# Batch norm statistics in one pass about the first group's mean, in the three batch norm layers of a four-layer graph network

## The chip, the cores and the metric

The kernel runs on one core of a Trainium2 chip. The metric is the device time of one execution in microseconds (us). Engines are called by name: TensorE (PE in the rows, its weight loads PEld), VectorE (DVE), ScalarE (ACT), GpSimd (POOL) and SyncE (SP).

## What is computed

Four graph layers follow one another on 3,125 nodes of 64 features and 100,000 edges. Layers 0, 1 and 3 end with a batch norm over all nodes, and each layer ends with a residual sum and a layer norm over the 64 features. For the change only this matters, with `out` the layer's node sums:

```
mean = out.mean(axis=0);  var = out.var(axis=0)          # over the 3,125 nodes
out  = (out - mean) * rsqrt(var + 1e-5) * gamma + beta   # layers 0, 1, 3
x    = layernorm(x + out)                                # layer 0: x + gelu(out + x)
```

Layer 2 has no batch norm and is not touched.

## The kernel before

Each layer runs as phases with a barrier of all engines between them: a projection, an edge phase of hundreds of microseconds (gathers, scans over edges sorted by target), and a closing phase, `finish_layer(layer)`, in which node sums become the layer's output. The change lies in `finish_layer` alone.

The 3,125 nodes lie on 125 partitions (`N`), 25 columns each (`K` = 25), 64 features a column: one whole tile such as `Y` is 125 x 1600. The 25 columns are worked off in groups, `MERGES`: in layers 0 and 3 five groups of four columns and a last one of five, in layer 1 six groups of four and a last one of a single column. `LAST` is the number of the last group.

- GpSimd gathers each node's last scan row, column by column, into `GN`. `rows_in[g]` tells VectorE that a group has arrived; `GC` holds carries between partitions.
- VectorE runs `merge(g)`: it joins `GN` and `GC` (in layers 0 and 1 with factors for which `arguments(g)` prepares exponents and ScalarE's `merge_factors(g)` takes the exponentials). In layers 0 and 3 the last operation of `merge(g)` writes `Y` and counts up `y_ready`.
- In layer 1 the merged rows go through a projection: TensorE transposes a group's columns (line 1712), ScalarE copies them to `AT` (`take_turned`), TensorE multiplies by `WO_T` into `PO` (line 1719), and VectorE's `take_projected(g)` adds the residual into `Y` (line 1900) and counts up `y_ready`.
- TensorE's `column_sums(g)` sums `Y` over nodes by matmuls with a tile of ones, one column (64 wide) at a time, 25 in all, into the bank `PB` (line 1700). It follows one group behind the projection in layer 1.
- After the last group the statistics are finished in two passes. VectorE turns `PB` into the mean (line 1953) and subtracts it from `Y` in four parts (`BN_PARTS`, line 1955); ScalarE squares each part into `SQ` (line 1780); TensorE sums the squares in matmuls up to 512 wide into `PV` (line 1729). VectorE reduces `PV` (line 1959), forms the variance (1961), ScalarE takes its root (1782), VectorE inverts it (1964), and scaling, residual and layer norm follow (lines 1965 to 1979).

All float32 matmuls appear in the trace as two records each, each with its own weight load. Every engine works its own instructions strictly in the order of the code. An instruction that waits therefore holds up all that stand behind it on that engine. `Steps` (`st`) makes VectorE wait for its own earlier results.

## Time and profile before

| | us |
|---|---|
| median of three runs | 5994.63 |
| lowest and highest of them | 5991.22 and 5998.03 |
| the profiled execution's own time | 5976.61 |
| its span in the trace | 5974.8 |

Positions in the trace are microseconds from the start of the span. The closing phases of layers 0, 1 and 3 lie at about 1506 to 1579, 3335 to 3420 and 5898 to the end of the span.

### The profile page before, as it was taken

The numbers are of one execution on the slowest core, as the hardware profiler recorded it, in microseconds if no ns is written. First come the engines' busy times: TensorE is split into PE (matmuls) and PEld (weight loads), VectorE is DVE, ScalarE is ACT, GpSimd is POOL, SyncE is SP. The second block draws the span as 40 slices with busy tenths as digits, with TensorE's granted clock in tenths as the row PEclk, the third lists the DMA queues.
The fourth block names the chain that finished last, engine by engine and source line by source line (L and its number), as shares of the span: only waits on it lengthen the run. The fifth ranks groups of instructions, "written<-read, shape, count | busy, mean of one in ns | idle before, by whom it ended". The sixth has DMA issues, their size and how long they took to land. (4 is left out here: it accounts for less than half of the span.)

```text
span 5974.8 us, 49069 instructions
## 1 busy us (share of the span) xinstructions
PE 2715.4 (45%) x12353; PEld 2189.7 (37%) x12353; DVE 3550.8 (59%) x5306; ACT 1957.4 (33%) x3175; POOL 3812.8 (64%) x3569
## 2 busy tenths in 40 slices
PE   1555555556299999999999510000000610000001
PEld 0333333333188888888888410000000410000000
DVE  4666665656489999999999635555555522222223
ACT  0455545545134444444444222222222311111111
POOL 5555555555477777777777356666666067777774
PEclk8888787878599999999999655555555855555555
DMA  7565555655378888888888323333332631111111
GB/s 278 192 204 193 197 190 197 202 185 197 111 295 313 311 312 313 317 315 314 311 311 314 86 80 97 98 93 101 95 99 78 285 111 52 50 48 48 50 48 38
DMA packets 393537, 1064.66 MB, mean 178 GB/s; under 512 B 140390, under 2 KB 163490, under 8 KB 352228
## 3 DMA queue, kind: packets, MB, share of 16 engines
q1 hardware_dynamic: 229156, 753.21, 33.8%
q0 software_dynamic: 107840, 167.64, 10.4%
q10 hardware_dynamic: 56448, 142.93, 7.0%
q14 instruction: 78, 0.64, 0.0%
q8 instruction: 15, 0.25, 0.0%
HBM read 671.77 MB, written 391.75 MB: 178 GB/s over the span
## 5 line engine op out<-in xcount | busy, mean ns | idle before, releaser
L1361 PE MATMUL COLS<-CF,XF 128*128 128x256 f32 x6272 | 1485.2, 379 | 5.6 <-DVE XF L1469 5.6
L1361 PEld LDWEIGHTS COLS<-CF,XF 128*128 128x128 f32 x6272 | 1134.5, 190 | 129.8 <-DVE XF L1469 6.0
L777 POOL DMA_INDIRECT G<-xl_tab,IDX_src x784 | 761.1, 971 | 599.3 <-issue 424.6
L777 POOL DMA_INDIRECT G<-rel_tab,IDX_rel x784 | 804.0, 1026 | 408.3 <-issue 267.3
L893 ACT ACTIVATE OUT<-SC 128x576 f32<-128x576 f32 (+3 forms) x392 | 573.5, 1463 | 1492.2 <-issue 786.1
L1688 PE MATMUL CP<-IDENT,LROW 128*68 128x128 f32 (+1 forms) x12 | 3.4, 422 | 2232.9 <-DVE SM L1809 1139.2
L777 POOL DMA_INDIRECT G<-kv_tab,IDX_src x784 | 741.5, 946 | 354.1 <-issue 281.4
L1328 POOL DMA_INDIRECT G<-x_tab,SRC x784 | 773.9, 987 | 236.2 <-issue 214.4
L1688 PEld LDWEIGHTS CP<-IDENT,LROW 128*68 128x68 f32 (+1 forms) x12 | 1.5, 157 | 2234.3 <-DVE SM L1809 1140.3
L830 DVE TENSOR_TENSOR MSG<-G,EW 128x512 f32<-128x512 f32 x98 | 100.0, 1020 | 816.4 <-DMA G<-rel_tab,IDX_rel 807.3
L1000 PE MATMUL WK<-B2R,ONER 128*128 128x512 f32 x392 | 250.3, 638 | 575.3 <-ACT WKV L1051 475.3
L1003 PE MATMUL WK<-W,HT 128*128 128x256 f32 x1568 | 487.6, 441 | 0.0
L1469 DVE TENSOR_TENSOR XF<-XT,SHB 128x4096 f32<-128x4096 f32 x98 | 432.6, 4414 | 0.0
L1003 PEld LDWEIGHTS WK<-W,HT 128*128 128x128 f32 x1568 | 357.6, 228 | 64.9
L1364 PE MATMUL COLS<-CF_HI,X 128*128 128x256 f32 x784 | 366.9, 468 | 0.0
L1000 PEld LDWEIGHTS WK<-B2R,ONER 128*128 128x128 f32 x392 | 87.3, 223 | 700.9 <-issue 601.3
L837 DVE TENSOR_TENSOR_SCAN SC<-DEC,MSG 128x612 f32<-128x612 f32 (+1 forms) x196 | 272.6, 1391 | 115.5 <-DMA GS<-dst_shifted,AT_SEG 89.2
L1313 POOL TENSOR_TENSOR MSG<-RW,EX 128x1024 f32<-128x1024 f32 x98 | 280.8, 2865 | 62.1 <-issue 38.5
L1303 POOL TENSOR_TENSOR LAST<-LAST,X 128x1024 f32<-128x1024 f32 x98 | 232.3, 2371 | 114.7 <-ACT X L1389 114.7
L1051 ACT ACTIVATE WKV<-WK 128x1024 f32<-128x1024 f32 x196 | 199.4, 1017 | 300.8 <-remote 196.2
L821 DVE TENSOR_TENSOR TURNS<-G,EX 128x512 f32<-128x512 f32 x98 | 102.0, 1040 | 284.8 <-ACT DEC L867 263.0
L1498 DVE SCALAR_TENSOR_TENSOR Q<-Q,SAME_HERE 128x128 f32<-128x128 f32 x783 | 264.3, 338 | 1.7 <-DMA Q<-spread_q 1.1
(262 smaller groups left out, 5722.9 us busy)
## 6 DMA issues: line engine op xcount, KB each, us to landing
SHB<-ea9t SPq DMA_DIRECT2D x196, 1024.0 KB
wkv_tab<-WKV SPq DMA_DIRECT2D x98, 1024.0 KB
WKV<-wkv_tab SPq DMA_DIRECT2D x98, 1024.0 KB
scan<-OUT ACTq DMA_DIRECT2D x196, 288.0 KB
scan<-OUT ACTq DMA_DIRECT2D x98, 576.0 KB
rel_tab<-YS SPq DMA_DIRECT2D x25, 2048.0 KB
RAW<-spread SPq DMA_DIRECT2D x196, 256.0 KB
spread_q<-ZQ SPq DMA_DIRECT2D x98, 512.0 KB
```

Source lines behind the costliest of these rows:

```text
L777: pool.indirect_dma_start(out=self.G[g][b][:, c, :], out_offset=None, in_=tab, in_offset=bass.IndirectOffsetOnAxis(ap=self.IDX[which][b][: ...
L837: nc.vector.tensor_tensor_scan(flat(SC[b][:, 0:R, :]), flat(self.DEC[b][:, :, :]), flat(self.MSG[:, :, :]), 0.0, ALU.mult, ALU.add)\
L893: nc.scalar.activation(self.OUT[b][:, :, 0:WD], SC[b][:, 0:WD, 1:1 + C].rearrange("p r j -> p j r"), ACT.Copy).then_inc(self.copied_out, 1)
L1000: nc.tensor.matmul(WK[:, 512 * i:512 * i + 512], ONER[:, :], B2R[:, :, :].rearrange("p a n -> p (a n)"), start=True, stop=False)
L1003: last = nc.tensor.matmul(WK[:, 512 * i + 256 * a:512 * i + 256 * a + 256], HT[b][:, a, cc * P:(cc + 1) * P], W2[:, :], start=False, stop= ...
L1303: nc.gpsimd.tensor_tensor(LAST[:, :], LAST[:, :], X4[b][:, :].bitcast(F32), ALU.subtract).then_inc(low, 1)
L1313: nc.gpsimd.tensor_tensor(e.MSG[:, 0:128, 1:1 + C].rearrange("p (h c) j -> p h c j", c=CH), RW[b][:, :, 128:256].rearrange("p j (h c) -> p ...
L1328: pool.indirect_dma_start(out=e.G[0][b][:, col, :], out_offset=None, in_=x1_tab, in_offset=bass.IndirectOffsetOnAxis(ap=SRC[:, at:at + 1], ...
L1361: nc.tensor.matmul(acc, XF[b][:, k, edges_], CF[:, k, :], start=(k == 0), stop=False)
L1364: nc.tensor.matmul(acc, X4[b][:, edges_], CF_HI[:, :], start=False, stop=False)
L1469: nc.vector.tensor_tensor(XF[b][:, 0:4, :], XT[:, :].unsqueeze(1).to_broadcast([P, 4, C * P]), SHB[b][:, 0:4, :], ALU.mult).then_inc(made, 1)
L1498: nc.vector.scalar_tensor_tensor(out=Q[b][:, j, :], in0=row, scalar=SAME_HERE[b][:, j:j + 1], in1=Q[b][:, j, :], op0=ALU.mult, op1=ALU.add)\
```

## The change

In each batch norm layer the mean of the first group alone (4 columns, 500 nodes) is formed as soon as that group's `Y` stands (`first_mean`, into the free bank `CP`). All groups are shifted by it, and the sums of the shifted values and of their squares are taken group by group. At the end the variance is the mean square less the square of the mean of the shifted values, and this mean is subtracted from `Y`. How the shift reaches `Y` differs by layer:

- layer 0: groups 0 and 1 are shifted by VectorE (`shift`), later groups get `bias - first mean` in place of the bias in `merge`'s last operation, so without a further one;
- layer 1: groups 0 and 1 are shifted by VectorE; for groups 2 to 6 TensorE adds, behind each column's projection and into the same place of `PO`, a matmul of one row of ones with the negated mean;
- layer 3: VectorE shifts every group.

```diff
-                BN_PARTS = [(0, 8), (K - 1, K), (8, 16), (16, K - 1)]
...
+                        def first_mean():
+                            pe.wait_ge(y_ready, 1)
+                            for k in range(4):
+                                last = nc.tensor.matmul(CP[0][:, 0:64], ONES[N, :], Y[N, k, :], start=(k == 0),
+                                                        stop=(k == 3))
+                            last.then_inc(bn_first, 1)
+
                         def column_sums(g):
                             k0, m = MERGES[g]
-                            pe.wait_ge(y_ready, g + 1)
+                            if layer == 1 and g >= 2:
+                                pe.wait_ge(y_ready, g + 1)
+                            else:
+                                pe.wait_ge(shifted, g + 1)
                             for k in range(k0, k0 + m):
                                 last = nc.tensor.matmul(PB[:, 0:64], ONES[N, :], Y[N, k, :], start=(k == 0),
                                                         stop=(k == K - 1))
...
+                            pe.wait_ge(squared, g + 1)
+                            for a in range(k0, k0 + m, 4):
+                                b = min(a + 4, k0 + m)
+                                last = nc.tensor.matmul(PV[:, 0:(b - a) * 64], ONES[N, :],
+                                                        SQ[N, a:b, :].rearrange("p k f -> p (k f)"),
+                                                        start=(a == 0), stop=(b == K))
...
+                                less_mean = layer == 1 and g >= 2
+                                if less_mean:
+                                    pe.wait_ge(mean_known, 1)
                                 for c in range(m):
                                     last = nc.tensor.matmul(PO[g % 2][N, c * 64:c * 64 + 64],
                                                             AT[0:FE, (k0 + c) * P:(k0 + c) * P + NP], weights,
-                                                            start=True, stop=True)
+                                                            start=True, stop=not less_mean)
+                                    if less_mean:
+                                        last = nc.tensor.matmul(PO[g % 2][N, c * 64:c * 64 + 64], ONES[0:1, N],
+                                                                SM[0:1, 0, :], start=False, stop=True)
                                 last.then_inc(agg_mm, 1)
-                            if batch_norm and g >= 1:
-                                column_sums(g - 1)
+                            if batch_norm and g == 1:
+                                first_mean()
+                            if batch_norm and g >= 3:
+                                for j in range(0 if g == 3 else g - 2, g - 1):
+                                    column_sums(j)
                         if batch_norm:
+                            column_sums(LAST - 1)
                             column_sums(LAST)
-                            for part, (k0, k1) in enumerate(BN_PARTS):
-                                pe.wait_ge(squared, part + 1)
-                                last = nc.tensor.matmul(PV[:, 0:(k1 - k0) * 64], ONES[N, :],
...
+                        def squares(g):
+                            k0, m = MERGES[g]
+                            if layer == 1 and g >= 2:
+                                act.wait_ge(y_ready, g + 1)
+                            else:
+                                act.wait_ge(shifted, g + 1)
+                            nc.scalar.activation(SQ[N, k0:k0 + m, :], Y[N, k0:k0 + m, :], ACT.Square).then_inc(squared, 1)
...
+                            if layer == 0 and g >= 2:
+                                tt(Y[N, ks, :], GN[N, ks, 0:64], over_nodes(SM[:, 0, :])[:, ks, :], ALU.add)\
+                                    .then_inc(shifted, 1)
+                                return
...
+                        def shift(g):
+                            k0, m = MERGES[g]
+                            if g == 0:
+                                v.wait_ge(bn_first, 1)
+                                st.then(nv.tensor_scalar(SM[:, 1, :], CP[0][:, 0:64], 1.0 / (4 * NP), None, ALU.mult))
...
+                            v.wait_ge(y_ready, g + 1)
+                            tt(Y[N, k0:k0 + m, :], Y[N, k0:k0 + m, :], over_nodes(SM[:, 1, :])[:, k0:k0 + m, :],
+                               ALU.subtract).then_inc(shifted, 1)
+                            st.wait()
...
                             v.wait_ge(bn_sum, 2)
-                            st.then(nv.tensor_reduce(SM[:, 6, :], PV[:, :].rearrange("p (k f) -> p f k", f=64), AX.X,
-                                                     ALU.add))
-                            nv.tensor_scalar(SM[:, 3, :], SM[:, 6, :], 1.0 / NODES, 1e-5, ALU.mult, ALU.add)\
-                                .then_inc(bn_var, 1)
+                            st.do(nv.tensor_scalar(SM[:, 2, :], PB[:, 0:64], 1.0 / NODES, None, ALU.mult))
+                            st.do(nv.tensor_reduce(SM[:, 6, :], PV[:, 0:256].rearrange("p (k f) -> p f k", f=64), AX.X,
+                                                   ALU.add))
+                            st.wait()
+                            st.then(tt(SM[:, 1, :], SM[:, 2, :], SM[:, 2, :], ALU.mult))
+                            st.then(nv.scalar_tensor_tensor(out=SM[:, 3, :], in0=SM[:, 6, :], scalar=1.0 / NODES,
+                                                            in1=SM[:, 1, :], op0=ALU.mult, op1=ALU.subtract))
+                            nv.tensor_scalar(SM[:, 3, :], SM[:, 3, :], 0.0, 1e-5, ALU.max, ALU.add).then_inc(bn_var, 1)
+                            for a, b in halves(0, K):
+                                st.do(tt(Y[N, a:b, :], Y[N, a:b, :], over_nodes(SM[:, 2, :])[:, a:b, :], ALU.subtract))
+                            st.wait()
                             v.wait_ge(bn_sd, 1)
```

The first place at which the order matters is TensorE in layer 1. Before, this is what stands there for the groups 4 and 5 and the end (`TP` is the transposed group, `PO` the projection, `PB` and `PV` the two sums):

```order
L1712 MATMUL TP_2<-IDENT,GN 128x125 x4
L1719 MATMUL PO_4<-WO_T,AT 125x64 x4
L1700 MATMUL PB<-Y,ONES 128x64 x4
L1712 MATMUL TP_2<-IDENT,GN 128x125
L1719 MATMUL PO_4<-WO_T,AT 125x64
L1700 MATMUL PB<-Y,ONES 128x64 x5
L1729 MATMUL PV<-SQ,ONES 128x512
L1729 MATMUL PV<-SQ,ONES 128x64
L1729 MATMUL PV<-SQ,ONES 128x512 x2
```

After the change this is what TensorE does for group 4 of layer 1, from its transposes to those of group 5:

```order
L1731 MATMUL TP_2<-IDENT,GN 128x125 x4
L1741 MATMUL PO_4<-WO_T,AT 125x64
L1745 MATMUL PO_4<-SM,ONES 125x64
L1741 MATMUL PO_4<-WO_T,AT 125x64
L1745 MATMUL PO_4<-SM,ONES 125x64
L1741 MATMUL PO_4<-WO_T,AT 125x64
L1745 MATMUL PO_4<-SM,ONES 125x64
L1741 MATMUL PO_4<-WO_T,AT 125x64
L1745 MATMUL PO_4<-SM,ONES 125x64
L1711 MATMUL PB<-Y,ONES 128x64 x4
L1718 MATMUL PV<-SQ,ONES 128x256
L1731 MATMUL TP_2<-IDENT,GN 128x125
```

Between two groups' transposes stand four correction matmuls (line 1745) and one sum of squares (line 1718) more than before, and the sums taken there belong to the group two places back.

The second place is ScalarE in layer 0, where the last exponentials (`GN`, `GC` with four or five columns) and the squares of before stand so:

```order
L1744 ACTIVATE GN<-GN 125x4x4
L1744 ACTIVATE GC<-GC 125x4x4
L1744 ACTIVATE GN<-GN 125x5x4
L1744 ACTIVATE GC<-GC 125x5x4
L1780 ACTIVATE SQ<-Y 125x512
L1780 ACTIVATE SQ<-Y 125x64
L1780 ACTIVATE SQ<-Y 125x512 x2
```

With the change the same stretch of ScalarE reads:

```order
L1767 ACTIVATE GN<-GN 125x4x4
L1767 ACTIVATE GC<-GC 125x4x4
L1791 ACTIVATE SQ<-Y 125x256
L1767 ACTIVATE GN<-GN 125x5x4
L1767 ACTIVATE GC<-GC 125x5x4
L1791 ACTIVATE SQ<-Y 125x256 x2
L1791 ACTIVATE SQ<-Y 125x320
```

The squares of groups 3, 4 and 5 stand behind the exponentials of the last group, those of group 2 ahead of them.

The third place is VectorE at the end of layer 0, from the last group's `Y` to the inverse of the deviation; the piece of the difference is the same in the other two layers but for its first row:

```order
-L1953 TENSOR_SCALAR SM<-PB 128x64
-L1955 TENSOR_TENSOR Y<-Y,SM 125x512
-L1955 TENSOR_TENSOR Y<-Y,SM 125x64
-L1955 TENSOR_TENSOR Y<-Y,SM 125x512 x2
-L1959 TENSOR_REDUCE SM<-PV 128x64
-L1961 TENSOR_SCALAR SM<-SM 128x64
-L1964 RECIPROCAL SM<-SM 128x64
```

```order
+L2016 TENSOR_SCALAR SM<-PB 128x64
+L2017 TENSOR_REDUCE SM<-PV 128x64
+L2020 TENSOR_TENSOR SM<-SM 128x64
+L2021 SCALAR_TENSOR_TENSOR SM<-SM 128x64
+L2023 TENSOR_SCALAR SM<-SM 128x64
+L2025 TENSOR_TENSOR Y<-Y,SM 125x832
+L2025 TENSOR_TENSOR Y<-Y,SM 125x768
+L2028 RECIPROCAL SM<-SM 128x64
```

The subtraction of the mean has moved from ahead of the squares to behind the variance, and two short operations have been added.

## Rows read from the trace of the kernel before

**Rows 1.** Windows over the three closing phases: start and end, then columns as headed

```profile
core 0 of [0], span 5974.8 us
core 0: us, PE busy (x) PEld busy (x) DVE busy (x) ACT busy (x) POOL busy (x), PEclk, DMA share, GB/s
1506.00:1579.00 73.00, 19.15 (x63) 14.05 (x63) 42.73 (x129) 12.10 (x26) 25.63 (x26) 0.52 0.20 51
3335.00:3420.00 85.00, 37.47 (x144) 29.53 (x145) 52.18 (x161) 12.27 (x32) 26.17 (x26) 0.52 0.31 66
5898.00:5967.00 69.00, 19.09 (x63) 13.97 (x63) 31.50 (x64) 7.14 (x11) 25.39 (x26) 0.52 0.11 27
```

**Rows 2.** Timeline of VectorE, end of layer 3: start, duration, operation, idle time before

```profile
5937.38 0.49 DVE L1879 TENSOR_TENSOR GN<-GN,GC 125x320 f32<-125x320 f32 x1 [3.94 <-DMA GN<-scan,END_AT]
...
5939.31 0.49 DVE L1893 SCALAR_TENSOR_TENSOR Y<-Y,KEEP 125x320 f32<-125x320 f32 x1 [0.38 <-DVE Y L1890]
...
5944.06 2.03 DVE L1955 TENSOR_TENSOR Y<-Y,SM 125x512 f32<-125x512 f32 x4
5951.35 0.69 DVE L1959 TENSOR_REDUCE SM<-PV 128x64 f32<-128x512 f32 x1 [5.26 <-PE PV L1729]
5952.08 0.20 DVE L1961 TENSOR_SCALAR SM<-SM 128x64 f32<-128x64 f32 x1
5952.60 0.55 DVE L1964 RECIPROCAL SM<-SM 128x64 f32<-128x64 f32 x1 [0.32 <-ACT SM L1782]
```

**Rows 3.** Timeline of TensorE, end of layer 3

```profile
5940.73 2.40 PE L1700 MATMUL PB<-Y,ONES 125*128 125x64 f32 x10 [4.33 <-DVE Y L1893]
5945.47 5.78 PE L1729 MATMUL PV<-SQ,ONES 125*128 125x512 f32 x8 [2.35 <-ACT SQ L1780]
```

**Rows 4.** Timeline of ScalarE, end of layer 3

```profile
5944.79 1.97 ACT L1780 ACTIVATE SQ<-Y 125x512 f32<-125x512 f32 x4 [42.85 <-DVE Y L1955]
```

**Rows 5.** Timeline of VectorE, layer 0

```profile
1537.52 0.18 DVE L1851 TENSOR_TENSOR MX<-GN,GC 125x16 f32<-125x16 f32 x1 [0.73 <-DMA GN<-scan,END_AT]
...
1544.69 0.43 DVE L1890 TENSOR_TENSOR Y<-GN,VEC 125x256 f32<-125x256 f32 x1 [0.25 <-DVE GN L1879]
...
1551.70 0.49 DVE L1890 TENSOR_TENSOR Y<-GN,VEC 125x320 f32<-125x320 f32 x1
...
1563.27 0.55 DVE L1964 RECIPROCAL SM<-SM 128x64 f32<-128x64 f32 x1 [0.32 <-ACT SM L1782]
```

**Rows 6.** Timeline of ScalarE, layer 0

```profile
1548.54 0.22 ACT L1744 ACTIVATE GN<-GN 125x20 f32<-125x20 f32 x1 [10.07 <-DVE GC L1853]
```

**Rows 7.** Timeline of TensorE, end of layer 0

```profile
1552.25 2.40 PE L1700 MATMUL PB<-Y,ONES 125*128 125x64 f32 x10 [2.23 <-DVE Y L1890]
1556.35 5.57 PE L1729 MATMUL PV<-SQ,ONES 125*128 125x512 f32 x8 [1.71 <-ACT SQ L1780]
```

**Rows 8.** Timeline of TensorE, layer 1

```profile
3374.01 1.94 PE L1719 MATMUL PO<-WO_T,AT 128*125 128x64 f32 x8 [0.68 <-ACT AT L1750]
3375.75 1.92 PE L1700 MATMUL PB<-Y,ONES 125*128 125x64 f32 x8
3377.46 1.04 PE L1712 MATMUL TP<-IDENT,GN 125*128 125x125 f32 x4
3379.18 1.94 PE L1719 MATMUL PO<-WO_T,AT 128*125 128x64 f32 x8 [0.68 <-ACT AT L1750]
...
3392.96 0.41 PE L1712 MATMUL TP<-IDENT,GN 125*128 125x125 f32 x1
3393.74 0.68 PE L1719 MATMUL PO<-WO_T,AT 128*125 128x64 f32 x2 [0.37 <-ACT AT L1750]
```

**Rows 9.** Timeline of VectorE, layer 1

```profile
3372.10 0.42 DVE L1900 TENSOR_TENSOR Y<-PO,KEEP 125x256 f32<-125x256 f32 x1
...
3404.28 0.69 DVE L1959 TENSOR_REDUCE SM<-PV 128x64 f32<-128x512 f32 x1 [5.40 <-PE PV L1729]
...
3405.52 0.55 DVE L1964 RECIPROCAL SM<-SM 128x64 f32<-128x64 f32 x1 [0.32 <-ACT SM L1782]
```

**Rows 10.** Line 1719, layers 1 and 2: duration ns least/median/most, first and last start

```profile
L1719 PE MATMUL PO<-WO_T,AT x50: 415/417/471, 3361.9 to 3394.0; 128*125 128x64 f32 x50
L1719 PE MATMUL PO<-W,AT x50: 412/413/468, 4610.7 to 4652.0; 64*125 64x64 f32 x50
```

**Rows 11.** Windows in layer 1 and, next two, in narrow matmuls of a later projection

```profile
3375.00:3394.00 19.00, 16.59 (x75) 15.14 (x75) 12.28 (x43) 2.71 (x8) 0.00 (x0) 0.50 0.00 0
3436.30:3438.30 2.00, 2.00 (x12) 2.00 (x11) 0.26 (x1) 0.00 (x0) 1.57 (x2) 1.00 0.12 40
3439.00:3441.00 2.00, 2.00 (x11) 2.00 (x10) 1.97 (x2) 0.00 (x0) 1.46 (x2) 0.50 0.49 150
```

More of the change, by code:

```diff
@@ L1701, in column_sums @@
                                                         stop=(k == K - 1))
-                            if k == K - 1:
+                            if g == LAST:
+                                last.then_inc(bn_sum, 1)
+                            pe.wait_ge(squared, g + 1)
[4 more added lines that the diff above has]
+                                                        start=(a == 0), stop=(b == K))
+                            if g == LAST:
                                 last.then_inc(bn_sum, 1)
@@ L1766, in _ @@
                                 take_turned(g - 1)
+                            if batch_norm and g >= 3:
+                                for j in range(0 if g == 3 else g - 2, g - 1):
+                                    squares(j)
                             if layer == 2:
@@ L1777, in _ @@
                         if batch_norm:
-                            for part, (a, b) in enumerate(BN_PARTS):
-                                act.wait_ge(centred, part + 1)
-                                nc.scalar.activation(SQ[N, a:b, :], Y[N, a:b, :], ACT.Square).then_inc(squared, 1)
+                            squares(LAST - 1)
+                            squares(LAST)
                             act.wait_ge(bn_var, 1)
@@ L1901, in take_projected @@
                                to_add[N, k0:k0 + m, :], ALU.add).then_inc(y_ready, 1)
+                        def shift(g):
[3 more added lines that the diff above has]
+                                st.then(nv.tensor_scalar(SM[:, 1, :], CP[0][:, 0:64], 1.0 / (4 * NP), None, ALU.mult))
+                                if layer == 0:
+                                    st.do(tt(SM[:, 0, :], vec("bias0"), SM[:, 1, :], ALU.subtract))
+                                if layer == 1:
+                                    nv.tensor_scalar(SM[:, 0, :], SM[:, 1, :], -1.0, None, ALU.mult)\
+                                        .then_inc(mean_known, 1)
+                            v.wait_ge(y_ready, g + 1)
+                            tt(Y[N, k0:k0 + m, :], Y[N, k0:k0 + m, :], over_nodes(SM[:, 1, :])[:, k0:k0 + m, :],
+                               ALU.subtract).then_inc(shifted, 1)
+                            st.wait()
                         def layer_norm(turn, k0, k1):
@@ L1943, in _ @@
                                 take_projected(g - 1)
+                            if layer == 1 and g == 2:
+                                for j in range(2):
+                                    shift(j)
+                            if layer in (0, 3) and g >= 1:
+                                for j in (range(2) if g == 1 else [g] if layer == 3 else []):
+                                    shift(j)
                             if layer == 2 and g == 4:
@@ L1951, in _ @@
                         if batch_norm:
-                            v.wait_ge(bn_sum, 1)
-                            st.then(nv.tensor_scalar(SM[:, 2, :], PB[:, 0:64], 1.0 / NODES, None, ALU.mult))
-                            for a, b in BN_PARTS:
-                                tt(Y[N, a:b, :], Y[N, a:b, :], over_nodes(SM[:, 2, :])[:, a:b, :], ALU.subtract)\
-                                    .then_inc(centred, 1)
-                            v.wait_ge(centred, len(BN_PARTS))
-                            v.wait_ge(bn_sum, 2)
-                            st.then(nv.tensor_reduce(SM[:, 6, :], PV[:, :].rearrange("p (k f) -> p f k", f=64), AX.X,
-                                                     ALU.add))
-                            nv.tensor_scalar(SM[:, 3, :], SM[:, 6, :], 1.0 / NODES, 1e-5, ALU.mult, ALU.add)\
-                                .then_inc(bn_var, 1)
+                            if layer == 1:
+                                v.wait_ge(shifted, 2)
+                                v.wait_ge(y_ready, LAST + 1)
+                            else:
+                                v.wait_ge(shifted, LAST + 1)
+                            v.wait_ge(bn_sum, 2)
+                            st.do(nv.tensor_scalar(SM[:, 2, :], PB[:, 0:64], 1.0 / NODES, None, ALU.mult))
[9 more added lines that the diff above has]
+                            st.wait()
                             v.wait_ge(bn_sd, 1)
```

7 lines of the change are left out of this document (3 added, 4 removed).

## The prediction

> **What bounds the kernel now.** I read the windows over the closing phases first, then the timelines of VectorE, TensorE and ScalarE in each. The three phases that change are 73, 85 and 69 us long [rows 1], 227 us of a span of 5974.8, and a barrier ends each: whatever a phase gains or loses is gained or lost whole. In each the reader should look for what runs last.
>
> Layer 3 is the plain case. VectorE waits 3.94 us for gathered rows ahead of the last group [rows 2], so groups arrive at GpSimd's pace and all else has time. The last `Y` stands at 5939.31 + 0.49 = 5939.80 [rows 2]; TensorE starts on it at 5940.73, 0.93 later [rows 3]. Then everything goes in turn: the last column sums, the subtraction (2.03 us for all of `Y`), the squares, and 5.78 us of squares' sums [rows 2 to 4]; the inverse starts at 5952.60, 12.80 us after `Y`. This tail is what the change attacks.
>
> Layer 0 has the same tail: `Y` at 1551.70 + 0.49 = 1552.19, the inverse at 1563.27, 11.08 us [rows 5]. Here VectorE rarely waits for rows (0.73 us at 1537.52 [rows 5]).
>
> Layer 1 differs. From 3374.01 TensorE goes round without a rest but the 0.68 us in which ScalarE copies the transposes [rows 8]: four transposes and the copy take 3379.18 - 3377.46 = 1.72 us, projection 1.74, column sums 1.71, together 5.17 a group. In 19 us it is busy for 16.59, VectorE for 12.28 [rows 11]. TensorE sets the pace of layer 1, and the change gives it more to do.
>
> **Prices on TensorE.** A 64 wide float32 matmul is two records; eight records take 3377.46 - 3375.75 = 1.71 us, 0.214 each [rows 8], so 0.43 a matmul, though each record is shown as some 0.42 long [rows 10]: they overlap. The sums of squares, six records 512 wide and two 64 wide, take 5.57 us [rows 7], so (5.57 - 0.43) / 6 = 0.86 a wide record. A 256 wide record, not in this stage, I put at half, 0.43, hence 0.86 for four columns' squares; the sum over a layer is the same 5.57 as before, only earlier. Bounds: 0.214 (a narrow record) and 0.54 (half a wide one plus half a narrow one).
>
> The correction matmul has one row of weights, which no row shows. Its result is 64 wide like the projection's. Projections with 64 rows of weights (layer 2) last 413 ns, those with 128 rows 417 [rows 10]: rows of weights don't count. So I take 0.214 a record, with 17 corrections of two records 7.3 us. Bounds: 0, if they slip wholly under their neighbours, and 0.417 a record, if the switch of weights lets nothing overlap, 14.2 us.
>
> The Trainium skill (TensorE: Matmul & The Clock Gate, LDWEIGHTS) has a load cost its columns over 1.2 GHz whatever the rows: an estimate of 0.104 us for 125 columns. That agrees with the equal 413 and 417 ns, but not with the pace of 0.214; by 0.104 the corrections would cost 3.5 us and the total end 3.7 lower.
>
> **The tail after the last sum.** Before, the inverse starts 1.25 us after the reduction of `PV` does (5951.35 to 5952.60 [rows 2]). After, there stand: the scaling of `PB` (overlapped by the reduction but for some 0.1), a reduction of 256 instead of 512 elements (I take 0.42, between 0.20 of a short operation and 0.69 of the old one [rows 2]), three short operations at 0.20 and a gap of 0.04 each, 0.7, then the subtraction of the whole of `Y`, 2.03 [rows 2], under which the root is hidden. 0.1 + 0.42 + 0.7 + 2.05 = 3.3, so 2.05 us more than before. The subtraction isn't removed; it changes place.
>
> **Layer 3, -4.6 us.** The added shift of each group but the last (0.42 to 0.49) fits into VectorE's waits of which 3.94 is the last [rows 2]; without them each group would cost 0.5. The last one is on the path: 5939.80, a hop of VectorE to itself, shift 0.49, a hop to TensorE. Such a hop took 0.93 [rows 3], and 0.06 in layer 0 (1552.19 to 1552.25 [rows 5, 7]). With one of each: 5941.3. Last sums: ten records, 2.14, and squares 0.86 + 0.43: 5944.7. The squares of the last group (about 0.44: 1.97 us for five times as many [rows 4]) lie under the column sums. Inverse at 5948.0 instead of 5952.60: -4.6, bounds -3.7 (both hops slow) and -5.5 (both fast).
>
> **Layer 0, -3.3 us.** At group 1 VectorE gains two short operations and two shifts, 2 x 0.2 + 2 x 0.43 + gaps, 1.3 us, of which the 0.73 us wait for rows swallows some; the rest, 0.55, makes the last `Y` stand at 1552.75. Later groups shift for nothing, since the bias is replaced. But TensorE now waits in order for squares, and ScalarE takes group 3's squares only behind the exponentials of group 5 (no table load stands between them in the order). These came at 1548.54 [rows 6], now 1549.1, while group 3's `Y` stood at 1544.69 + 0.43 = 1545.12 [rows 5]. Two exponentials and a square later, 1549.9, TensorE goes on: squares' sum to 1550.7, group 4 (1.71 + 0.86) to 1553.3, group 5 (2.14 + 1.29) to 1556.7. Inverse at 1560.0 instead of 1563.27: -3.3, bounds -1.5 (the whole 1.3 arrives, and wide records at 0.54) and -4.3.
>
> **Layer 1, +9.0 us.** `first_mean` (1.71) sits where group 0's column sums did, in a rest. `mean_known` comes from VectorE behind `take_projected(1)` (3372.10 + 0.42 [rows 9]) and two short operations, about 3373.0, ahead of the projection at 3374.01. From there TensorE has: group 2's projection with corrections 3.42, a wait of about 0.6 for VectorE (its four added operations cost it 1.5); three full rounds of transposes and copy (1.72), doubled projection (3.42): 15.4; the last single column, 0.78 + 0.85; six groups' sums at 1.71 + 0.86: 15.4; the last column's 0.86. Sum 37.3, so 3411.3 instead of 3404.28 [rows 9]: +7.0. Of it 7.3 are the corrections; all else that left the tail returns as work TensorE does anyway. With the longer tail the inverse starts at 3414.5 instead of 3405.52: +9.0. Bounds: 1.7 with corrections at 0, 15.9 at 0.417.
>
> **Sum.** -4.6 - 3.3 + 9.0 = +1.1 us on 5976.61, the profiled execution's own time, which is 18 below the median shown; the same +1.1 on the median gives **5995.7**. With layer 1 between 1.7 and 15.9 the sum lies between -6.2 and +8.0; the other bounds add about 2 either way: 5987 to 6006. What a measurement of this kernel can tell from no change, 0.2%, is 12 us.
>
> **Rivals.**
>
> - *TensorE has room in layer 1.* Corrections slip under other work: -6.2, 5988. For: records are shown twice as long as their pace. Against: the pace is the same over all narrow matmuls [rows 8]. 0.10.
> - *TensorE's clock rises in layer 1*, since it rests less. The granted clock there is 0.50, the lower of the two levels (1.2 and 2.4 GHz) [rows 11]. A narrow stream kept its pace at either level, 12 and 11 records in 2 us at 1.00 and 0.50 [rows 11], so only the six 256 wide sums would halve: -2.6, 5993. The skill's page on TensorE (Part 1) has sustained activity release the throttle; the rows speak against it here, with 16.59 of 19 us busy at 0.50. 0.05.
> - *Corrections dear*, near 0.417 a record: +8.0, 6003. 0.09. *No gain in layers 0 and 3*, because new hops and squares that wait fill the tail: +9, 6004. 0.04.
> - *Slower.* The switch between 128 rows and one row of weights stalls TensorE: with another 11 us over 34 records, from 0.54 a record on, it passes 12 us: 6008 and more. No row of 64 wide records comes near. 0.07.
> - *Faster.* Layer 1 is not held by TensorE and gains like layer 3: -12.5, 5982. Against it stands its unbroken round [rows 8]. 0.05.
>
> **How the numbers follow.** The forecast itself, layer 1 paying for the others within -4 to +6, has 0.60. No change within 0.2% holds it and the first four rivals: 0.88; faster 0.05, slower 0.07. The range 5987 to 6006 leaves out only the last two.
>
> **What would show it.** Layer 3: `PV` done before 5946, the inverse 4 to 5 us earlier. Layer 0: TensorE waiting for ScalarE's square of group 3. Layer 1: rounds of some 7.7 to 8 us from group 3 on, TensorE with no wait but for the copies, the correction records at 0.214; the inverse 9 us later. Wrong I'd be by the correction's price above all, by a pace in layer 1 that VectorE sets, or if VectorE's waits on itself in layer 0, such as the 0.25 at 1544.69 [rows 5], grow or go.

## The result and the profile after

The change makes the kernel slower by 0.22%: 6006.98 us against 5994.37 (medians of 23 runs each), ratio 1.0022, 95% interval 1.0014 to 1.0031, which is 8 to 19 us. The forecast was 5995.7, no change; the range ended at 6006.

The profiled execution after took 5998.4 us (span 5996.6). The edge phases between the changed places vary by several us from one execution to the next, so I compare the stages themselves: microseconds from the first transposes of the carries (line 1688 before, 1689 after; they start at 1507.82, 3336.02 and 5898.76 before, at 1514.86, 3339.94 and 5920.59 after) to the start of the inverse (line 1964 before, 2028 after), and to the end of the last operation that makes or shifts `Y`.

| | before: last `Y`, inverse | after: last `Y`, inverse | difference of the inverse | forecast |
|---|---|---|---|---|
| layer 0 | 44.37, 55.45 | 46.69, 54.05 | -1.40 | -3.3 |
| layer 1 | 58.66, 69.50 | 75.66, 84.85 | +15.35 | +9.0 |
| layer 3 | 41.04, 53.84 | 46.79, 53.80 | -0.04 | -4.6 |
| sum | | | +13.9 | +1.1 |

The sum of the stages, +13.9, lies in the measured 8 to 19. All three terms came out dearer than forecast: of the 12.8 us between +1.1 and +13.9, 6.35 are layer 1's, 4.56 layer 3's and 1.90 layer 0's.

TensorE in layer 1 after, against [rows 8] (timeline: start, duration, operation, idle time before it and what ended it):

```profile
3377.82 0.68 PE L1741 MATMUL PO<-WO_T,AT 128*125 128x64 f32 x2 [0.68 <-ACT AT L1773]
3378.43 0.68 PE L1745 MATMUL PO<-SM,ONES 1*125 1x64 f32 x2
3379.04 0.68 PE L1741 MATMUL PO<-WO_T,AT 128*125 128x64 f32 x2
...
3394.64 1.04 PE L1731 MATMUL TP<-IDENT,GN 125*128 125x125 f32 x4
...
3403.96 1.04 PE L1731 MATMUL TP<-IDENT,GN 125*128 125x125 f32 x4
...
3419.60 1.17 PE L1718 MATMUL PV<-SQ,ONES 125*128 125x256 f32 x2
3420.56 0.53 PE L1711 MATMUL PB<-Y,ONES 125*128 125x64 f32 x2
```

A projection and its correction follow each other 0.61 us apart, 1.22 a column where the projection alone took 0.43 [rows 8]. That is 0.79 more on 17 columns, 13.4 us, where 7.3 was put. A round takes 9.32 us (3394.64 to 3403.96) instead of 5.17. Two 256 wide records take 0.96 (3419.60 to 3420.56), 0.48 each, against 0.43 put and 0.54 as the bound. Windows over the middle of layer 1, columns as in [rows 1], against [rows 11]:

```profile
3381.00:3400.00 19.00, 17.64 (x62) 14.42 (x62) 8.23 (x26) 2.13 (x6) 0.00 (x0) 0.50 0.00 0
```

TensorE is busy for 17.64 of 19 us at a granted clock of 0.50, VectorE for only 8.23: TensorE still sets the pace.

VectorE at the end of layer 3 after, against [rows 2]:

```profile
5946.41 0.43 DVE L1922 TENSOR_TENSOR GN<-GN,HAS 125x256 f32<-125x256 f32 x1 [3.57 <-DMA IDX_rel<-relidx]
5947.11 0.42 DVE L1927 TENSOR_TENSOR Y<-GN,VEC 125x256 f32<-125x256 f32 x1 [0.28 <-DVE GN L1922]
5948.51 0.42 DVE L1930 SCALAR_TENSOR_TENSOR Y<-Y,KEEP 125x256 f32<-125x256 f32 x1 [0.97 <-issue]
5949.21 0.42 DVE L1951 TENSOR_TENSOR Y<-Y,SM 125x256 f32<-125x256 f32 x1 [0.28 <-DVE Y L1930]
...
5952.71 0.42 DVE L1922 TENSOR_TENSOR GN<-GN,HAS 125x256 f32<-125x256 f32 x1 [2.74 <-DMA IDX_rel<-relidx]
...
5959.71 0.42 DVE L1922 TENSOR_TENSOR GN<-GN,HAS 125x256 f32<-125x256 f32 x1 [2.74 <-DMA IDX_rel<-relidx]
...
5966.89 0.49 DVE L1951 TENSOR_TENSOR Y<-Y,SM 125x320 f32<-125x320 f32 x1
5971.25 0.22 DVE L2016 TENSOR_SCALAR SM<-PB 128x64 f32<-128x64 f32 x1 [3.87 <-PE PV L1718]
...
5974.39 0.55 DVE L2028 RECIPROCAL SM<-SM 128x64 f32<-128x64 f32 x1
```

The tail did shrink: from the last shift's end (5967.38) to the inverse it takes 7.01 us, where 12.80 passed behind the last `Y` before. But the last shift ends at 46.79 of the stage instead of the forecast 42.5 or so (before, `Y` at 41.04), although GpSimd's last gather ended at 36.87 (37.07 before). The reader should look at the starts: 5946.41, 5947.11, 5948.51, 5949.21, 5952.71 lie whole multiples of 0.70 us apart. A group takes 7.00 us (5952.71 to 5959.71). I call this the slow stretch. Before it is there too, but milder: of a group's four operations only the last one waits, and these last ones start 4.90, 5.60 and 6.30 us apart, again whole multiples of 0.70 (the fourth is the one at 5939.31 [rows 2]):

```profile
5922.51 0.42 DVE L1893 SCALAR_TENSOR_TENSOR Y<-Y,KEEP 125x256 f32<-125x256 f32 x1 [0.58 <-DVE Y L1890]
...
5927.41 0.43 DVE L1893 SCALAR_TENSOR_TENSOR Y<-Y,KEEP 125x256 f32<-125x256 f32 x1 [0.23 <-DVE Y L1890]
...
5933.01 0.42 DVE L1893 SCALAR_TENSOR_TENSOR Y<-Y,KEEP 125x256 f32<-125x256 f32 x1 [0.51 <-DVE Y L1890]
```

The others follow each other 0.46 us apart, so a group stayed under the 5.0 us in which GpSimd gathers four columns. After, four of a group's five operations wait. Why the stretch is harder after than before, the traces don't show. One packet of the queue that carries instructions falls just ahead of it (DMA queues of the run after in the 2 us from 5941 on: packets, MB, share of 16 engines):

```profile
q14 instruction: 1, 0.01, 1.3%
```

Layer 0 after, TensorE and ScalarE around the last group, against [rows 6, 7]:

```profile
1557.90 0.22 ACT L1767 ACTIVATE GN<-GN 125x20 f32<-125x20 f32 x1 [6.21 <-DVE GC L1886]
1558.13 0.71 ACT L1791 ACTIVATE SQ<-Y 125x256 f32<-125x256 f32 x2
```

```profile
1558.58 1.22 PE L1718 MATMUL PV<-SQ,ONES 125*128 125x256 f32 x2 [2.10 <-ACT SQ L1791]
```

TensorE waits 2.10 us for group 3's square, which stands behind the last exponentials as forecast. These come at 1557.90 - 1514.86 = 43.0 of the stage; before it was 1548.54 - 1507.82 = 40.7 [rows 6].

### The profile page after: what moved, and what is told of

Read it like the earlier page. It is cut to its first block and busy times, and to the rows that moved or that the text cites. A ratio compares the mean times of both kernels' runs of the same rounds, so it can differ in the third digit from the quotient of the medians.

```text
span 5996.6 us, 49256 instructions
## 1 busy us (share of the span) xinstructions
PE 2725.9 (45%) x12429; PEld 2206.0 (37%) x12429; DVE 3557.0 (59%) x5321; ACT 1957.9 (33%) x3182; POOL 3816.8 (64%) x3569
## 3 DMA queue, kind: packets, MB, share of 16 engines
q0 software_dynamic: 107840, 167.64, 10.4%
```

## Experiments

Each ratio is to the kernel before, run in the same session; its median lay between 5991 and 6059 us there. Runs without a ratio were executed once, and only their trace is read.

### The price of a correction in layer 1

**All 128 rows of weights in the correction.** The same corrections, with 128 rows of ones and a 128th of the mean in each.

```diff
-    last = nc.tensor.matmul(PO[g % 2][N, c * 64:c * 64 + 64], ONES[0:1, N], SM[0:1, 0, :], start=False, stop=True)
+    last = nc.tensor.matmul(PO[g % 2][N, c * 64:c * 64 + 64], ONES[:, N], SM[:, 0, :], start=False, stop=True)
```

> The changed kernel with the 17 corrections of layer 1 made by 128 rows of ones against the mean over 128, instead of one row: same count, same width, same place in PO directly behind the projection. In the changed kernel a projection and its correction start 0.61 us apart each, 1.22 a column, and layer 1 takes 84.85 us from the carries' transposes to the inverse, against 69.50 before. Theory A (TensorE loses time each time the number of weight rows changes, 128 to 1 and back): projection and correction at 0.43 each, 0.85 a column, layer 1 shorter by 17 x 0.37 = 6.2 us, 78.6. Theory B (accumulating at once onto what was just written stalls): 0.61 stays and so do 84.85 us.

Measured: inverse of layer 1 at 78.89, 5.96 earlier than after; ratio 1.0024 (1.0012 to 1.0036). The records:

```profile
3457.53 0.68 PE L1741 MATMUL PO<-WO_T,AT 128*125 128x64 f32 x2 [0.68 <-ACT AT L1773]
3458.01 0.62 PE L1745 MATMUL PO<-SM,ONES 128*125 128x64 f32 x2
3458.43 0.62 PE L1741 MATMUL PO<-WO_T,AT 128*125 128x64 f32 x2
```

Now 0.42 apart, the price of [rows 8]. So the second write into the same place costs nothing of its own; the change from 128 rows of weights to one, and back, costs 0.19 us each time. In the run after, the record behind a change starts 0.35 us after the one ahead of it and the next one 0.27 later, as the second of a fresh stream does, instead of 0.21 each. That holds in both directions, and the two records of a one-row matmul are no further apart than the two of the projection next to it, so it is the change that costs and not the one row. From 128 to 125 rows, from a projection to the column sums of [rows 8], the step stays at 0.21.

The Trainium skill (TensorE: Matmul & The Clock Gate, Part 3) has a weight load overlap a running matmul only where it goes to other rows of the array. By that rule nothing should change here, since row 0 is taken by every one of these loads; the runs differ all the same, and none here shows loads to other rows.

**One wide correction.** One 256 wide matmul ahead of a group's projections, in the time in which TensorE waits for the copy.

```diff
+    nc.tensor.matmul(PO[g % 2][N, 0:m * 64], ONES[0:1, N], SM[0:1, 0, :].unsqueeze(1).to_broadcast([1, m, 64]),
+                     start=True, stop=False)
     pe.wait_ge(agg_c, g + 1)
...
-    start=True, stop=not less_mean)
+    start=not less_mean, stop=not less_mean or c == m - 1)
```

> The changed kernel with one correction for a whole group of layer 1, one row of ones against the negated mean repeated for each column (256 wide), placed ahead of the projections and ahead of the wait for ScalarE's copy. Theory A (change of row count): two changes a group instead of eight, projections at 0.43 again, the wide matmul of 0.86 partly in the 0.68 us wait: a round shorter by 2.6 to 3.2 us, layer 1 by 11 to 13 to 72 to 74 us. Theory B (accumulating at once): projections now follow on what another matmul has just written, the first at least stalls, but the others less; also shorter, by 9 to 12. If corrections did not matter: 84.85 stays.

Measured: 75.02, the last `Y` at 66.02; ratio 1.0015 (1.0005 to 1.0026). Of the 15.35 us, 9.83 are gone. What stays is mostly no longer the corrections': TensorE now waits 2.57 and 1.23 us for VectorE's merges ahead of the transposes of groups 2 and 3.

**No correction on TensorE.** VectorE shifts the residual `KEEP` for the groups 2 to 6 once, 1.29 us, and the projections stand alone again.

```diff
-    nv.tensor_scalar(SM[:, 0, :], SM[:, 1, :], -1.0, None, ALU.mult).then_inc(mean_known, 1)
+    st.do(tt(KEEP[N, 8:K, :], KEEP[N, 8:K, :], over_nodes(SM[:, 1, :])[:, 8:K, :], ALU.subtract))
```

> The changed kernel without any correction on TensorE: in layer 1 VectorE subtracts the first group's mean once from the residual (KEEP, columns 8 to 24) that take_projected adds for groups 2 to 6, about 1.3 us of VectorE at group 2. Theory (corrections and what they do to the projections are the whole loss of layer 1): rounds of TensorE fall from 9.3 to 6.0 us, layer 1 to about 71.5 us, 13.4 less than changed and 2 more than before; whole kernel within 6 us of before. Rival (the order of the sums of squares within TensorE's stream costs of itself): layer 1 stays above 76.

Measured: 74.30; ratio 1.0018 (1.0006 to 1.0030). The corrections' removal gives 10.55 us, 2.9 less than their price. TensorE and VectorE in that run show where it went:

```profile
3457.18 1.09 PE L1730 MATMUL TP<-IDENT,GN 125*128 125x125 f32 x4 [2.73 <-DVE GN L1905]
```

```profile
3451.18 1.29 DVE L1941 TENSOR_TENSOR KEEP<-KEEP,SM 125x1088 f32<-125x1088 f32 x1
3456.43 0.69 DVE L1905 TENSOR_TENSOR GN<-GN,GC 125x512 f32<-125x512 f32 x1
```

The shift of `KEEP` stands ahead of group 3's merge on VectorE, and TensorE waits 2.73 us for that merge.

The ratios of these three runs overlap that of the change, so the whole kernel doesn't tell them apart from it: what each edit saves is read in the stage of one trace alone.

**Layer 1 as before the change**, layers 0 and 3 with it: the old code stands again where `one_pass` is false.

```diff
+                one_pass = layer in (0, 3)
...
-                            if batch_norm and g == 1:
+                            if one_pass and g == 1:
                                 first_mean()
...
+                            if batch_norm and not one_pass and g >= 1:
+                                column_sums(g - 1)
```

> Layers 0 and 3 as in the changed kernel, layer 1 as before (two passes, no shift). Theory (layer 1 alone makes the kernel slower): layer 1 at 69.5 us again, layers 0 and 3 at -1.4 and between 0 and -4.6 us against before; the kernel faster than before by 1 to 6 us. Rival (layers 0 or 3 lose too, through added waits of VectorE on itself while rows are gathered): not faster than before, and layer 3's last Y stands over 45 us behind the carries' transposes as in the changed kernel (46.3), not 41.0 as before.

Measured: stages 54.00, 68.63, 53.91, together -2.3 against before; ratio 0.9995 (0.9985 to 1.0006). The slowdown is layer 1's; and layers 0 and 3 alone gain nothing that can be measured.

### The slow stretch in layer 3

**40 and 112 memsets of one element each on VectorE, ahead of its wait for the carries**, where it idles for 9.5 us after.

```diff
     st.do(tt(ADD[N, :, :], X[N, :, :], over_nodes(vec(f"beta{layer}")), ALU.add))
+    if layer == 3:
+        for i in range(112):
+            st.do(nv.memset(RES[N, i // 64, i % 64:i % 64 + 1], 0.0))
```

> The changed kernel with 40 one-element memsets added to VectorE in layer 3, ahead of its wait for the carries, where it idles for 9 us. In the changed kernel VectorE's results of groups 2 to 4 of layer 3 reach the next instruction only on a grid of 0.70 us, a group takes 7.0 us, and the last Y stands 46.2 to 46.9 us behind the carries' transposes (41.0 before). The grid begins where a packet of instructions is fetched in the middle of the gathers (5941.9 in the changed kernel's trace, 5918.7 before). Theory C (the fetch among the gathers starts it): 40 instructions earlier the fetch falls ahead of the second half of the gathers, the grid is gone or ends early, last Y at 40 to 42 us, inverse at 47 to 49. Rival D (the gathers alone, or the added waits of VectorE on itself): fetch or not, last Y stays at 46 to 47 and the inverse at 53 to 54.

> As the one with 40, but 112 memsets: the next fetch then comes 16 instructions behind its place in the changed kernel if a packet holds 128, so a group or two later. Theory C: groups run without the grid until then, and with it after: last Y between 41.5 and 46 us, and the begin of the grid beside the fetched packet again. Rival D: grid from group 2 on as in the changed kernel, last Y at 46 to 47.

Measured: the packet came earlier, 4.4 and 4.7 us behind the transposes instead of 21; the inverse at 69.35 and 71.08, far later than any theory had it. VectorE in the run with 112:

```profile
5934.44 0.09 DVE L1878 MEMSET RES<- 125x1 f32 x5
5936.00 0.06 DVE L1878 MEMSET RES<- 125x1 f32 x1 [1.47 <-issue]
5937.41 0.06 DVE L1878 MEMSET RES<- 125x1 f32 x1 [1.35 <-issue]
...
5972.39 1.83 DVE L1878 MEMSET RES<- 125x1 f32 x75 [0.62 <-issue]
```

Five memsets ran at once, the next 32 took 36 us, the last 75 took 1.83. A memset of one element waits for nothing; in the slow stretch the starts step by 0.70, 1.40 or 2.10 us all the same, now and then with two memsets in one step. A second packet, at 5984.34 of this run, brings no stretch: VectorE's groups go on in steps of 0.46 us.

**The residual shifted once in layer 3**, instead of a shift for each group: one operation less a group.

```diff
+    if layer == 3:
+        st.do(tt(KEEP[N, 8:K, :], KEEP[N, 8:K, :], over_nodes(SM[:, 1, :])[:, 8:K, :], ALU.subtract))
...
-    for j in (range(2) if g == 1 else [g] if layer == 3 else []):
+    for j in range(2) if g == 1 else []:
```

> The changed kernel with layer 3 shifted by another way: VectorE subtracts the first group's mean once from the residual (KEEP, columns 8 to 24, 1.3 us) that the last operation of merge adds, so groups 2 to 5 have no operation more than before. If each hop of VectorE to itself costs 0.70 or 1.40 us on the grid whatever starts it, a group falls from 7.0 to 5.6 or 6.3 us and last Y to 42 to 44 us behind the carries' transposes; if the grid is only an effect of the fetch, the fetch moves by a few instructions and the same holds. If the delay of layer 3 has nothing to do with the added operation: 46 to 47.

Measured: a group takes 5.60 us instead of 7.00, and the last `Y` comes at 45.20, not at the 42 to 44 expected, and the inverse at 53.77. So the shift costs 1.40 us a group, but with as many operations a group as before, and one shift of `KEEP` of 1.29 us, the last `Y` is still 4.2 us later than before: most of the delay is the stretch itself, not the operation added. TensorE was held by the same stretch:

```profile
5985.26 0.48 PE L1711 MATMUL PB<-Y,ONES 125*128 125x64 f32 x1 [2.24 <-DVE Y L1930]
5987.34 0.26 PE L1711 MATMUL PB<-Y,ONES 125*128 125x64 f32 x1 [1.60 <-issue]
5988.03 1.54 PE L1711 MATMUL PB<-Y,ONES 125*128 125x64 f32 x6 [0.43 <-issue]
```

Column sums that need no new result have 1.60 and 0.43 us between them, and their starts at 5987.34 and 5988.03 are those of VectorE's two last operations on `Y` to the hundredth. So the stretch isn't VectorE's alone.

**The 112 memsets timed**, in six executions instead of one.

> The same kernel as the one with 112 one-element memsets on VectorE ahead of the carry wait of layer 3, now timed. Its trace had the inverse of layer 3 at 71.1 us, 17.3 us later than the changed kernel. Theory E, VectorE's slow stretch during the gathers is there in every execution: ratio to before 1.0022 (the changed kernel's) + 17.3/5995 = 1.0051 (1.0040 to 1.0062). Rival F, the stretch comes with the recording of a trace and unrecorded executions don't have it: the memsets hide in the 9 us carry wait, ratio 1.0022 or, since the changed kernel's layer 3 too would be faster unrecorded, the same 1.0012 to 1.0031.

Measured: 1.0055 (1.0040 to 1.0069), against 1.0022 of the change. The 20 us between the two ratios are about what the memsets cost in the trace (16.6 us in this run's, 17.3 in the last), so the stretch is no accident of one execution. A span and a granted clock were recorded for each of the six, so these runs can't show an execution without any recording.

**64 and 100 memsets at the very start of layer 3's closing phase**, ahead of VectorE's first copy.

```diff
+    if layer == 3:
+        for i in range(64):
+            st.do(nv.memset(RES[N, i // 64, i % 64:i % 64 + 1], 0.0))
     for g in range(groups):
         last = SC[1][:, :, C:C + 1].rearrange("p r j -> p (r j)")
```

> The changed kernel with 64 one-element memsets on VectorE at the very start of layer 3's closing phase, ahead of all its other work there, so that the instruction packet of the phase is fetched ahead of the carries' transposes or, where it is fetched later, at another place than 21.3 us behind them. Theory G, the slow stretch follows from a fetch inside the phase: with the fetch at or ahead of the start and no other until the gathers end, VectorE's steps of the merges are 0.46 us apart throughout, the last shift ends at 41 to 42.5 us behind the transposes, and the inverse comes at 48 to 49.5. Rival H, the stretch follows from where in the code VectorE is, or from the gathers, whatever was fetched when: last shift at 46 to 47, inverse at 53 to 54, as in the changed kernel.

> As the run with 64 memsets at the phase's start, with 100: the fetch moves by 36 instructions more. Theory G: where the packet is fetched ahead of the gathers and none within them, inverse at 48 to 49.5; where another packet falls into the gathers, the stretch begins there and the inverse comes between 49 and 54. Rival H: 53 to 54 again.

Measured: inverse at 45.83 and 46.24. VectorE in the run with 64:

```profile
5944.09 0.65 DVE L1830 MEMSET RES<- 125x1 f32 x22 [13.03 <-PEq L1194]
5949.46 0.06 DVE L1830 MEMSET RES<- 125x1 f32 x1 [4.72 <-issue]
...
5958.56 0.80 DVE L1830 MEMSET RES<- 125x1 f32 x32 [0.64 <-issue]
...
5989.81 0.42 DVE L1915 TENSOR_TENSOR GN<-GN,GC 125x256 f32<-125x256 f32 x1 [2.84 <-DMA GN<-scan,END_AT]
5990.27 0.42 DVE L1925 TENSOR_TENSOR GN<-GN,HAS 125x256 f32<-125x256 f32 x1
...
5998.23 0.49 DVE L1954 TENSOR_TENSOR Y<-Y,SM 125x320 f32<-125x320 f32 x1
6005.73 0.55 DVE L2031 RECIPROCAL SM<-SM 128x64 f32<-128x64 f32 x1
```

The stretch now falls on the memsets, from 5944.74 to 5958.56, with its packet at 5945.9. The phase behind it has none: steps 0.46 us apart while GpSimd gathers, the last shift at 38.82, the inverse 8.0 us earlier than after. Not all of this is VectorE's: GpSimd's last gather ends at 34.56 of the stage (34.69 with 100 memsets), 2.3 us earlier than after. The stretch is paid ahead instead, 13.8 us; the one execution took 6029.97 us (before: 5992.4), which alone proves nothing.

**64 memsets ahead of the barrier**, at the end of layer 3's edge phase, where VectorE stands idle for 13 us and no gather is in flight.

```diff
     chunks(v, step)
+    for i in range(64):
+        nc.vector.memset(PAD[:, i:i + 1], 0.0).then_inc(padded, 1)
```

> The changed kernel with 64 one-element memsets on VectorE at the end of layer 3's edge phase, ahead of the barrier at which VectorE stands idle for 13 us and while GpSimd gathers nothing. Theory G (the slow stretch needs both an instruction packet fetched there and gathers of GpSimd in flight): the 64 memsets run without stalls in about 2 us, no packet is fetched from the phase's first to its last gather, VectorE's steps of the merges are 0.46 us apart, last shift at 38 to 40 us behind the transposes, inverse at 45 to 47 (53.8 in the changed kernel), and the phase starts no later behind the barrier. Rival I (the stretch belongs to the code behind a barrier, and memsets only absorb it where they stand behind that barrier): the 64 memsets change nothing in the phase, inverse at 53 to 54.

Measured: the phase as hoped for, inverse at 46.13, 7.7 us earlier than after. Some 2 of these are GpSimd's: its last gather ends at 34.97, since it sends the carries 5.98 us behind the transposes instead of 9.17. Its pause ahead of them shrank; why, no run shows. GpSimd after, then here:

```profile
5929.76 1.02 POOL L1661 DMA_INDIRECT carry<-CROW,CARRY_AT  x1 [4.32 <-remote]
6014.15 1.74 POOL L1664 DMA_INDIRECT carry<-CROW,CARRY_AT  x1 [1.12 <-issue]
```

But the memsets did not run in 2 us; VectorE, and then the windows over that stretch:

```profile
5984.07 0.42 DVE L1233 MEMSET PAD<- 128x1 f32 x19
5984.99 0.06 DVE L1233 MEMSET PAD<- 128x1 f32 x1 [0.50 <-issue]
5987.09 0.06 DVE L1233 MEMSET PAD<- 128x1 f32 x1 [2.04 <-issue]
...
6005.99 0.66 DVE L1233 MEMSET PAD<- 128x1 f32 x26 [0.64 <-issue]
6007.59 0.22 DVE L1833 COPY LROW<-SC 128x64 f32<-128x64 f32 x1 [0.94 <-PEq L117]
```

```profile
5984.00:6007.00 23.00, 0.00 (x0) 0.00 (x0) 2.16 (x65) 1.11 (x1) 0.00 (x0) 0.50 0.03 12
```

In these 23 us TensorE and GpSimd do nothing, one store moves, and still the memsets stand from 5984.99 to 6005.99, 21 us, with an instruction packet between 5985 and 5986. Gathers are not needed for the stretch; that half of the theory has fallen. And the stretch now holds up the barrier: 23.6 us from the edge phase's last scan to the first copy, 13.0 after.

### A combined kernel

Without corrections, with `KEEP` shifted once in layers 1 and 3 (in layer 1 behind group 3's merge), column sums 256 wide like those of the squares, and half of the last subtraction done while TensorE sums the last squares:

```diff
-    for k in range(k0, k0 + m):
-        last = nc.tensor.matmul(PB[:, 0:64], ONES[N, :], Y[N, k, :], start=(k == 0), stop=(k == K - 1))
+    for a in range(k0, k0 + m, 4):
+        b = min(a + 4, k0 + m)
+        last = nc.tensor.matmul(PB[:, 0:(b - a) * 64], ONES[N, :], Y[N, a:b, :].rearrange("p k f -> p (k f)"),
+                                start=(a == 0), stop=(b == K))
...
+    v.wait_ge(squared, LAST + 1)
+    st.do(tt(Y[N, a0:b0, :], Y[N, a0:b0, :], over_nodes(SM[:, 2, :])[:, a0:b0, :], ALU.subtract))
     v.wait_ge(bn_sum, 2)
```

> All that the runs point to at once: no corrections on TensorE, the residual shifted once in layers 1 and 3 (in layer 1 behind merge of group 3, so that TensorE's transposes don't wait for it), the column sums 256 wide like those of the squares (0.86 instead of 1.71 for a group), and half of the last subtraction while TensorE still sums the last squares. From the changed kernel: layer 1 at 64 to 67 us (84.85 changed, 69.5 before), layer 0 at 51.5 to 53 (54.05, 55.45), layer 3 at 48 to 51 (53.8, 53.8): 8 to 14 us less than before, 20 to 27 less than the changed kernel, ratio to before 0.9975 to 0.9990. If TensorE's column sums don't fall with the width, layer 1 stays above 68 and the whole within 5 us of before.

Measured: 51.72, 61.90, 50.51, together -14.7 us in the stages; ratio 0.9984 (0.9971 to 0.9998). The interval lies below 1 and below that of the change (1.0014 to 1.0031): it beats both kernels. In layer 1 TensorE's granted clock rose while groups were still worked off. After, it stayed at 0.50 throughout that phase; before, it rose only behind the last group (0.61 from 3400 to 3406). Windows, columns as in [rows 1]:

```profile
3366.00:3376.00 10.00, 6.87 (x25) 5.73 (x25) 8.82 (x25) 2.12 (x8) 0.00 (x0) 0.51 0.01 2
3376.00:3386.00 10.00, 7.90 (x49) 6.44 (x47) 6.27 (x25) 4.09 (x10) 0.00 (x0) 1.00 0.00 0
```

In the run without corrections, with column sums 64 wide, it stayed at 0.50 too. Which of this kernel's changes raised it, no run shows.

**With 64 memsets ahead of layer 3's barrier, and ahead of layer 0's too.** The edit is that of the run before, in the edge phases of layer 3 and of layers 0 and 3.

> The combined kernel (ratio 0.9984) with the same 64 memsets ahead of layer 3's barrier. Theory G: the inverse of layer 3 at 44 to 46 instead of 50.5, ratio to before 0.9984 - 5.5/5995 = 0.9975 (0.9960 to 0.9988). Rival I: layer 3 at 50 to 51, ratio 0.9984.

> As the last, with 64 memsets ahead of layer 0's barrier as well. Theory G: where no packet is fetched within layer 0's gathers, its last shift comes 2 us earlier (44.5 instead of 46.4) and the inverse at 49.5 instead of 51.7, ratio 0.9971 (0.9957 to 0.9985). Rival I: as the run before. If a packet still falls into layer 0's gathers, layer 0 stays at 51.7 and the ratio is that of the run before.

Measured: layer 3 at 44.68 and 43.88, 5.8 and 6.6 earlier; layer 0 at 51.59 in the second, where packets still fell into the phase; ratios 0.9985 (0.9974 to 0.9997) and 0.9989 (0.9978 to 1.0001). In the first of them 23.5 us pass from the last scan to layer 3's first copy, 13.1 in the combined kernel: layer 3 gains 5.8 us, and the barrier ahead of it loses 10.4. In the second a packet falls into layer 3 as well, 8.3 us behind the transposes, and no stretch is seen behind it.

## Why the prediction was wrong

- *Layer 1, the correction's price: too low.* Put at 0.214 a record, 7.3 us in all, it measured 13.4: on its own 0.214 a record, and 0.19 more for each change between 128 rows and one row of weights. The term's other 9.0 - 7.3 = 1.7 us came out near 2 (15.35 - 13.4), and with 128 rows in the corrections the stage stands 9.39 us above before (78.89 against 69.50), where 9.0 was forecast. The step that failed is "rows of weights don't count": the two records compared there are each from a stream of equal rows, and tell nothing of a switch. The bound of 0.417 held it (13.4 against 14.2), but dear corrections were given a chance of only 0.09. The estimate of 0.104 us from the Trainium skill (TensorE: Matmul & The Clock Gate, LDWEIGHTS), whatever the rows, is further off still: the trace has 0.61 us for the two records of one matmul.
- *Layer 3, the shift: wrong.* "The added shift of each group but the last fits into VectorE's waits" failed. In the slow stretch a group takes 7.00 us, and 5.60 without the shift, against the 5.0 of its gathers: nothing is left of the waits, and the shift costs 1.40 us a group instead of nothing. The last shift ends 4.3 us later than forecast (46.79 against 42.5). The trace of before had the sign of it: waits of 0.58, 0.23, 0.51 and 0.38 us of VectorE on its own results in that phase, but the prediction names such waits for layer 0 alone, as a way to be wrong. Where the stretch is drawn ahead, the inverse comes at 45.8 to 46.2, against the forecast 49.2; some 2 us of this lead are the earlier gathers. The tail was well sized: 7.0 us behind the last shift (7.4 with 100 memsets), 6.7 forecast.
- *Layer 0: the mechanism right, the size not.* The wait for group 3's square is there, and the gain is 1.9 us smaller. The last shift came 2.3 us later in the stage instead of 0.55. There too the starts step by 0.70 us around an instruction packet, after as before. VectorE's idle times in these steps sum to 6.10 us, 4.26 before, and the 1.84 more are about what is missing. But no run took the stretch out of layer 0, so that it is the cause there is only argued.
- *Held:* the longer tail (3.14 us, 5971.25 to 5974.39, against 3.3), the 256 wide record (0.48 against 0.43), the clock (0.50 in layer 1), TensorE as the pace of layer 1, and *no gain in layers 0 and 3* as a rival of its own (+9 forecast), which came together with dear corrections instead of alone. No case had both; that sum is what was measured.

What starts and ends the slow stretch stays open. Seen in every stretch of layer 3: one instruction packet, from 1 us behind its beginning to some 11 us ahead of it (with `KEEP` shifted once, VectorE waiting for the carries in between), and steps of 0.70 us or multiples, for 14 to 38 us. With `KEEP` shifted once, TensorE was held too. A packet alone isn't enough, as the one at 5984.34 in the run with 112 memsets shows. The Trainium skill (Runtime: NRT & Kernel Launch, Instruction fetch mechanics) has fetches mostly hidden, and a taken branch to code not yet loaded stall. The 21 us of stalled memsets with TensorE and GpSimd idle don't agree with hidden, if they belong to the fetch; whether a branch stands behind it no run here shows, nor whose instructions the packet carries.

## What to carry to other kernels

A small matmul slipped between others is priced by the switch as well as by its own size: with one row between neighbours of 128 the two switches cost nearly as much here as the work, so give it as many rows as its neighbours, or put it where the engine waits anyway. A wait ahead of a chain of short dependent operations is room only if the chain's steps are as short there as elsewhere; look whether their starts lie on a grid. And a saved or hidden stall is gained only if it doesn't come back ahead of the next barrier.

## What the runs showed of the hardware that was not expected

- Changing between 128 rows and one row of weights costs TensorE 0.19 us each time in narrow float32 matmuls (0.61 against 0.42 us); changing between 128 and 125 rows costs nothing (0.21 a record on both sides).
- Around an instruction packet the instructions can start only every 0.70 us or a multiple of it, for 14 to 38 us, even memsets of 0.06 us on VectorE with TensorE and GpSimd idle and, after the first 3 us, no transfer running (the 21 us ahead of the barrier).
- TensorE's granted clock rose from 0.51 to 1.00 (from the lower level, 1.2 GHz, to the upper, 2.4 GHz) in layer 1 of the combined kernel, with sums 256 wide, busy for 6.87 of the 10 us ahead; in the changed kernel, with column sums and corrections 64 wide, busy for 17.64 of 19 us, it stayed at 0.50.
